# A recommendation tower on eight cores: GpSimd's pause between gathers, and one-hot blocks placed anew between VectorE and ScalarE

**Trace summary.** One profiled execution on the slowest core, in us unless ns is written; L12 is line 12 of the kernel. 1 busy time (PEld: TensorE's weight loads), 2 busy tenths in 40 slices (PEclk: granted clock), 3 DMA queues, 4 the chain that ended last, 5 costly groups with the idle time before them and its releaser, 6 DMA issues.

```text
span 117.0 us, 3367 instructions; the slowest of 8 cores (114.6 to 117.0 us)
## 1 busy us (share of the span) xinstructions
PE 103.6 (89%) x1283; PEld 60.3 (52%) x1283; DVE 83.9 (72%) x95; ACT 56.4 (48%) x66; POOL 67.2 (57%) x83
## 2 busy tenths in 40 slices
PE   4949595679599899999999999999999999996893
PEld 4935233345246453544655445655555456464891
DVE  2399891799049695399999839979995999823211
ACT  4392595999699999399999310010001000011212
POOL 0098999898898989889898988980000000000000
PEclk9999999999999999999999999999999999999679
DMA  0999980089701986109841015600000000000000
GB/s 13 216 224 288 301 270 9 6 200 225 283 20 14 200 254 229 17 6 242 261 158 17 11 18 82 190 11 11 0 3 6 0 0 0 6 0 0 6 0 0
DMA packets 5537, 11.11 MB, mean 95 GB/s; under 512 B 1905, under 2 KB 2962, under 8 KB 5394
## 3 DMA queue, kind: packets, MB, share of 16 engines
q1 hardware_dynamic: 4098, 10.21, 31.3%
q0 software_dynamic: 1280, 0.66, 4.2%
q10 hardware_dynamic: 144, 0.03, 0.1%
HBM read 10.89 MB, written 0.00 MB: 93 GB/s over the span
## 4 chain that ended last, share of the span: by engine, by line
PE 75%; ACT 9%; issue 7%; DMA 6%; DVE 1%; SPq 0%; ACTq 0%; DVEq 0%
PE t_ps L463 29%; PE h_ps L477 22%; PE plain_ps L431 14%; ACT hot_ones L324 6%; DMA hot_tbl<-hot_tables_dram 6%; PE t_ps L547 3%; ACT hot_ones L328 2%; PE plain_ps L443 1%; PE t_ps L515 1%; PE t_ps L508 1%; PE h_ps L547 1%; PE plain_ps L547 1%; PE t_ps L533 1%; PE plain_ps L525 1%; DVE hot_ones L396 0%
## 5 line engine op out<-in xcount | busy, mean ns | idle before, releaser
L383 DVE TENSOR_TENSOR prod<-t_ps,x_cols 128x1024 f32<-128x1024 f32 (+3 forms) x60 | 61.8, 1084 | 16.9 <-PE t_ps L463 13.8
L291 POOL DMA_INDIRECT x_rows<-tbl_dram,idx x40 | 40.8, 1020 | 11.3 <-POOL pace L290 6.3
L463 PE MATMUL t_ps<-x_cols,w 32*128 32x256 f32 x420 | 40.0, 405 | 2.2 <-ACT x_cols L315 1.9
L463 PEld LDWEIGHTS t_ps<-x_cols,w 32*128 32x128 f32 x420 | 24.8, 183 | 16.8 <-issue 16.4
L477 PE MATMUL h_ps<-prod,dw 128*16 128x256 f32 x420 | 29.3, 382 | 0.0
L431 PE MATMUL plain_ps<-hot_ones,hot_tbl 128*32 128x256 f32 x336 | 23.1, 382 | 5.2 <-DMA hot_tbl<-hot_tables_dram 1.5
L328 ACT ACTIVATE hot_ones<-hot_ones,one 128x1024 f32<-128x1024 f32 x22 | 25.3, 1150 | 2.0
L290 POOL MEMSET pace<- 128x640 uint16 x39 | 26.2, 673 | 0.0
L324 ACT ACTIVATE hot_ones<-hot_ids,idx 128x1024 f32<-128x1024 uint16 x22 | 25.0, 1137 | 1.8 <-DMA idx<-ids_in_dram 1.8
L367 DVE TENSOR_SCALAR hot_ones<-hot_ids,idx 128x1024 f32<-128x1024 uint16 x20 | 19.3, 1013 | 3.0 <-DMA idx<-ids_in_dram 3.0
L431 PEld LDWEIGHTS plain_ps<-hot_ones,hot_tbl 128*32 128x32 f32 x336 | 11.3, 109 | 14.6 <-issue 9.9
(11 more groups left out here) (43 smaller groups left out, 24.1 us busy)
## 6 DMA issues: line engine op xcount, KB each, us to landing
hot_tbl<-hot_tables_dram SPq DMA_DIRECT2D x4, 512.0 KB, 6.4
hot_ids<-hot_ids_dram SPq DMA_DIRECT2D x5, 256.0 KB, 5.6
w<-w_dram SPq DMA_DIRECT2D x1, 1216.0 KB
w<-w_dram SPq DMA_DIRECT2D x1, 832.0 KB
x_rows<-tbl_dram,idx POOLq DMA_INDIRECT x40
hot_tbl<-hot_tables_dram SPq DMA_DIRECT2D x1, 640.0 KB
dw<-dw_dram SPq DMA_DIRECT2D x1, 592.0 KB
w<-w_dram SPq DMA_DIRECT2D x1, 576.0 KB
```

The source lines that it names most:

```text
L291: pool.indirect_dma_start(x_rows[:, n, t, E * c:E * c + E], None, dram[f"tbl_{ORDER[CF * J + c]}"], bass.IndirectOffsetOnAxis(ap=idx[:, at ...
L383: nc.vector.tensor_tensor(prod[:, o % PROD_RING, 0:n, :], slots_of(o), xj, ALU.mult).then_inc(s_prod, 1)
L463: last = nc.tensor.matmul(t_ps[:, o % T_RING, r % 2, slot, :], w[rows, W_BLOCK0[J] + I, :], x_cols[rows, I, :], start=True, stop=True, til ...
```

**Starting point.**

- time, median of 3 runs: 120.49 us (118.47 to 121.9)
- time of the profiled execution: 118.66 us
- its span, slowest core (all cores): 117.0 us (114.6 to 117.0)
- TensorE matmul busy: 103.6 us (89%)
- VectorE busy: 83.9 us (72%)
- ScalarE busy: 56.4 us (48%)
- GpSimd busy: 67.2 us (57%)
- TensorE busy from 8 to 32 us: 17.95 of 24 us
- TensorE busy from 32 to 60 us: 26.96 of 28 us
- TensorE busy from 60 to 101 us: 41 of 41 us

**Reference program.**

```python
e = jnp.stack([tbl_0[ids[:, 0]], ..., tbl_39[ids[:, 39]]], axis=1)   # (2048, 40, 32)
idx_i, idx_j = _pair_indices(40)                                     # the 780 pairs i < j
t = jnp.einsum('bpe,pef->bpf', e[:, idx_i, :], W)
p = jnp.einsum('bpf,bpf->bp', t, e[:, idx_j, :])
h = p @ dense_w + dense_b                                            # (2048, 16)
z = (h - mean(h)) * rsqrt(var(h) + 1e-3) * gamma + beta
h = concatenate([z, dense_ctx], axis=1)
h = maximum(h @ W_top1 + b_top1, 0)
h = maximum(h @ W_top2 + b_top2, 0)
y = h @ W_top3
```

**Change tried.** GpSimd's instruction between two gathers set 640 columns; now it sets one column, waits for that, sets it again and waits again. VectorE takes blocks 3 of chunk 1 and 1 and 3 of chunk 3, and gives up block 4 of chunk 3, so it makes 22 blocks instead of 20 and ScalarE 20 instead of 22; all of chunk 1's blocks on VectorE stand ahead of its first product. ScalarE's copies get new places.

```diff
 DVE_BEFORE = {
     (0, 0): 0, (0, 1): 0, (0, 2): 0, (0, 3): 0, (0, 4): 0, (0, 5): 0,
-    (1, 0): 0, (1, 1): 0, (1, 2): 0, (1, 4): 2, (1, 5): 2, (1, 6): 2,
-    (3, 0): 4, (3, 2): 4, (3, 4): 4,
+    (1, 0): 0, (1, 1): 0, (1, 2): 0, (1, 3): 0, (1, 4): 0, (1, 5): 0, (1, 6): 0,
+    (3, 0): 4, (3, 1): 4, (3, 2): 4, (3, 3): 4,
     (5, 0): 12, (5, 4): 13,
     (7, 0): 23, (7, 3): 25, (7, 6): 27,
 }
...
-_COPY_AFTER = [2, 4, 6, 9, 12, 15, 18, 22, 22, 22]
+_COPY_AFTER = [2, 3, 7, 9, 13, 15, 18, 20, 20, 20]
...
-PACE = 640
+PACE = 2
...
-        pace = sb("pace", [P, PACE], U16)
+        pace = sb("pace", [P, 1], U16)
...
                         if at:

-                            if at > 1:
-                                pool.wait_ge(s_pace, at - 1)
-                            nc.gpsimd.memset(pace[:, :], 1).then_inc(s_pace, 1)
+                            for link in range(PACE):
+                                nc.gpsimd.memset(pace[:, :], 1).then_inc(s_pace, 1)
+                                pool.wait_ge(s_pace, PACE * (at - 1) + link + 1)
                         pool.indirect_dma_start(
```

**Estimate beforehand.** TensorE's idle time before about 60 us, set by ScalarE's copies out of plain_ps, was to move the end: plus 4.4 us at chunk 4's copy, about 0.3 given back, sum plus 4.1, so 124.3 us, range 120.3 to 127.0.

**Outcome.** New time over old: 1.061, so slower.

The changed kernel is slower: 125.41 us median (124.64 to 127.17, 10 runs) beside 118.43 us (117.16 to 121.9, 10 runs) of the kernel before on the same chip. The ratio is 1.061, 95% interval 1.056 to 1.067, which is 7.0 us. The granted clock of TensorE, averaged over the span, was 0.97 to 1.00 on the cores before and 0.93 to 0.94 after.

A forecast was written before the change was run, and what follows sets the result against it.

The forecast's parts named there:

- the one that it named first: TensorE's early idle time: one-hot matmuls wait for ScalarE's copy of the chunk before out of the single plain_ps buffer; plus 4.1 us.
- the prediction's rival: Closer gathers release loads sooner, VectorE's two added blocks spare ScalarE 4.6 us: 117 us; faster by over 2% had chance 0.10.
- 0.3 us less per gather: GpSimd between gathers: two waited one-column sets take 0.5 us; eighth gather lands near 20.3 us, removing TensorE's 1.0 us wait.
- Later gathers are nobody's bottleneck: GpSimd's gathers after the eighth: claimed to hold up no engine; no size given.
- the copies behind more blocks: ScalarE's copies of chunks 2 and 4 stand behind four blocks instead of two and three; matmuls after chunk 4's copy plus 4.4 us.
- may add a little: TensorE's pause of some 5 us near 24 us may lower its granted clock; a little added time, no number.

**Why the prediction was right in direction and half wrong in its reasons.**

The forecast was slower, 124.3 us with 120.3 to 127.0; 125.41 us came. The main cause is not the one that it named first, and the number is nearer than the reasoning.

**The main cause: gathers further apart.** GpSimd's gathers now start 2.05 us apart instead of 1.77, and up to 3.3 instead of 2.0 early on. The sixteenth, the last of chunk 4, starts at 40.55 us instead of 33.96 on the slowest core, and on all eight cores the chain of work that ended last runs through GpSimd alone until that gather, then through the transposes of its rows to the picks of chunk 5. GpSimd's two waited sets alone, with all blocks and copies where they were, gave 124.9 us, a ratio of 1.053, beside the 1.061 of the whole change. The transposes of chunk 4 ran at 42.9 us instead of 37.0, 5.9 later, and the span grew by 6.3. With matmuls on constant data in TensorE's waits for rows, the changed kernel's spans on the cores that kept full clock were still 120.9 us, because those rows still came at 43.4.

**The second cause, as large by itself: the placement.** The new places of blocks and copies alone gave 126.27 us, a ratio of 1.058. In the changed kernel they are hidden behind the late rows, but they would remain: with one set between gathers, not waited for, so that the rows came early, the four cores that ran undisturbed still had spans of 120.5 us, 5.4 above before. So the prediction's rival, that closer gathers would let the kernel take 117 us, did not come either.

**The step that failed: "0.3 us less per gather".** The prediction took the two one-column sets with their waits for 0.5 us in place of 0.67 + 0.17 and had the eighth gather's rows land near 20.3 us (0.3 us at each of seven gaps would even be 2.1 us less than 22, not 1.7). They were used at 25.8 us on the slowest core and at 26.3 in the median. Two things were left out. First, the set of before was not waited for, only the one ahead of it, so the gather's own start went on beside it; in the changed kernel 0.77 us pass after the second set before the gather shows. With a single one-column set that was not waited for, this gap was 0.15 us and the gathers came every 1.21 us, where the changed kernel has 2.05 and before had 1.77. Second, a waited set takes 0.12 us by itself but about 0.55 us while VectorE makes one-hot blocks: two of them took 1.19 and 1.22 us at 6.61 and 9.90 us, when VectorE made thirteen blocks in a row, and 1.21 us at 24.20, when it made four, but 0.34 us at 15.70, when it made none. The Trainium skill says, in "SBUF — State Buffer", section "Who interferes with whom", that VectorE in a 2-port mode and GpSimd use one port pair and that "whoever issues first gets the shared pair for the whole instruction; the other fully blocks", and counts tensor_scalar among the operations that can do so where its operands allow it. The trace agrees as far as it goes: the sets grow by 0.4 us just beside those blocks, and the blocks fell from 1013 to 753 ns in the mean once GpSimd no longer set 640 columns. In which mode VectorE ran, no view shows.

**"Later gathers are nobody's bottleneck" failed with it.** It held for gathers of 1.77 us, where the rows of chunk 4 were waited for 0.15 us at most. At 2.05 us TensorE waited 1.9 to 4.5 us for them, by core.

**Right, and shown: the copies behind more blocks.** The prediction moved the copies of chunks 2, 3 and 4 from 24.2, 32.3 and 39.4 us to 28.3, 34.6 and 44.1, which made plus 4.1 us. With the new placement alone and TensorE's waits filled with matmuls, four cores kept a clock of 1.00. They had these copies at 28.4, 34.6 and 44.2 us in the median and a span of 119.3 us, 4.2 above the 115.1 of before (4.9 against cores of before at full clock). In the changed kernel's slowest core the copies stand at 28.3, 34.6 and 44.1 as well, but that is partly chance, since other cores had copy 4 at 45.0 to 48.1, and there it is not what TensorE waited for.

**Too small: the clock, "may add a little".** With the placement alone TensorE stood still 5.2 us, then ran at 0.50 (1.2 GHz) for 4.1 us and made 32 picks in 3.64 us instead of 1.93. The span was 123.4 us against 119.3 with the wait filled and the clock kept: 4.1 us, as much as the moved copies themselves. ScalarE's fixed order hands such a delay on: the four blocks ahead of the copy of chunk 4 begin only after the copy of chunk 3.

**That the number came near is luck.** The forecast added 4.1 us; 7.0 came. The time known for the kernel before was 120.49 us, the median of three runs, and 4.1 more is 124.6 (the forecast of 124.3 is 0.3 short of that). Over ten runs that kernel takes 118.43, and 4.1 more would be 122.5. And the 4.1 us were those of the placement without its clock, while late rows set the end in the changed kernel.

**What to carry to other kernels.**

A filler between two instructions costs its own time only if the next instruction can start up beside it; once the filler is waited for, the start of the next one is added, and a shorter filler can make a longer interval. Count the interval from start to start, and count it again where another engine shares the filler's path to memory. In a fixed order of blocks and copies, count which copy now stands behind how many blocks, and add what TensorE's clock loses behind every pause that this opens. Two parts of a change that delay the same consumer have to be tried alone: here each looked like the whole, and only the chain that ended last told which of them set the end. And take the time to which a forecast difference is added from enough runs: here the median of three was 2.1 us above that of ten, half of the difference forecast.

**What the runs showed of the hardware.**

- A gather (indirect DMA) issued behind a waited set showed 0.77 us after it; behind one that was not waited for, 0.15 to 0.19 us, or even before that set had ended where the set took 0.54 us. A waited one-column set took 0.12 us alone and about 0.55 us beside VectorE's one-hot blocks.
- VectorE's 128x1024 one-hot block took 1.00 us in the mean of thirteen in a row beside the 640-column sets (13.04 us, in the kernel with the new placement alone) and 0.68 us beside one-column sets (8.90 us for 13).
- After pauses of TensorE of 5.2 and 4.5 us its granted clock was 0.50 for the next 3 to 5 us. Matmuls on constant data that lasted as long as the pause kept it at 1.00 on four of eight cores in each of the two kernels that had them. In one of them the fill ended 2.5 to 2.9 us before the rows came on the other four, and the clock of core 0 was 0.67 over the next 10 us.
- With gathers every 1.2 us, the four cores of one die stood still: TensorE ended the 64 picks of chunk 0 by 33.7 us at the latest, but ScalarE's copy of them began only at 58.6 to 64.2 us, after the last gather had begun. The other die's cores did not stall at the same spacing, and with 1.77 or 2.05 us between gathers no core stalled. The mechanism is open.
